# Graph stage: the turn back of tile t+2 issued ahead of the turn of tile t

### What is the reference?

```python
h = ln(x) + segment_sum(ln(x)[src], dst)          # graph layer
z = h @ W.T + b
x = x + gamma * (z - mean) * rsqrt(var + 1e-5) + beta   # statistics over the 1250 rows
flat = ln(x)                                      # mixture
logits = flat @ router_w + router_b               # 16 experts, top 4
...
```

### What does the change do?

`NextNorm.tensor` gets a second hook, `ahead`, that is called before the turn of a tile. The graph stage puts the turn backs there. TensorE's queue is then: turn backs 0 and 1; then the turn back of tile t+2, the turn of tile t, the routing of tile t-1. The instructions and their semaphore waits are the same, only their order in TensorE's queue is another. The mixture stage calls the helper without hooks.

```diff
-    def tensor(self, nc, k, pe, behind=None):
+    def tensor(self, nc, k, pe, behind=None, ahead=None):
 
         for t in range(NT + 1):
+            if ahead:
+                ahead(t)
             if t < NT:
                 pe.wait_ge(self.rows, t + 1)
                 if t >= len(self.banks):
...
                 pe.wait_ge(k.router_in, 48)
                 pe.wait_ge(squared, 3 * DC)
-                for t in range(3):
+                for t in range(2):
                     turn_back(t)
 
-                def back_and_route(t):
-
-                    if t + 3 < NT:
-                        turn_back(t + 3)
-                    route(t)
-
-                nextnorm.tensor(nc, k, pe, back_and_route)
+                def back_ahead(t):
+
+                    if t + 2 < NT:
+                        turn_back(t + 2)
+
+                nextnorm.tensor(nc, k, pe, route, back_ahead)
```

### What does the profiler show before the change?

The page is one execution under the profiler, slowest core; times in us unless marked ns, Lnnn a source line. Parts: engine busy times, 40 slices in busy tenths (PEclk is TensorE's granted clock), DMA queues, the critical chain, the costliest instruction groups (busy, mean ns, idle before and its releaser), DMA issues. The chain is left out here.

```text
span 1650.7 us, 23005 instructions
## 1 busy us (share of the span) xinstructions
PE 1462.0 (89%) x7448; PEld 1103.9 (67%) x7449; DVE 736.8 (45%) x1438; ACT 644.4 (39%) x1118; POOL 353.2 (21%) x339
## 2 busy tenths in 40 slices
PE   5988799769999955799999899996999999989998
PEld 3565455555666634678778778775787788768833
DVE  6978540256000145566765765668541222223300
ACT  0123222414555531576775775764311222221100
POOL 0000000004322364211111111110022546653200
PEclk9999799756999985799999999998899999999999
DMA  3000695033666662042343433460243556654211
GB/s 93 0 0 0 268 409 214 25 108 103 211 204 219 202 203 82 19 67 42 57 70 45 57 57 40 55 153 1 78 99 101 169 193 205 203 182 110 62 31 31
DMA packets 114375, 184.39 MB, mean 112 GB/s; under 512 B 23264, under 2 KB 45792, under 8 KB 114305
## 3 DMA queue, kind: packets, MB, share of 16 engines
q0 software_dynamic: 39952, 72.72, 20.1%
q1 hardware_dynamic: 74333, 110.73, 19.3%
q10 hardware_dynamic: 20, 0.00, 0.0%
HBM read 95.01 MB, written 70.41 MB: 100 GB/s over the span
## 5 line engine op out<-in xcount | busy, mean ns | idle before, releaser
L1223 POOL DMA_DIRECT2D X<-OUTS x70 | 59.3, 848 | 366.7 <-ACT OUTS L1374 301.6
L1287 DVE TENSOR_TENSOR PTL<-turn,PTH 125x1000 fp32r<-125x1000 f32 (+1 forms) x160 | 121.8, 803 | 34.7 <-ACT PTH L1387 34.2
L275 PE MATMUL pA<-hot_src,hot_dst 125*125 125x500 bf16 (+1 forms) x576 | 114.9, 359 | 22.2 <-DVE hot_src L232 22.2
L1266 DVE CUSTOM_DVE_ANT_0 PROB<-score,NM 125x1250 f32<-125x1250 f32 x80 | 116.4, 1455 | 17.2 <-PE score L1469 17.1
L1387 ACT ACTIVATE PTH<-turn 125x1000 fp32r<-125x1000 f32 (+1 forms) x160 | 102.0, 690 | 52.5 <-PE turn L1504 52.2
L1092 PEld LDWEIGHTS mbank<-SLOTST,W 128*128 128x128 f32 x752 | 93.0, 197 | 42.9 <-issue 41.8
L984 DVE SCALAR_TENSOR_TENSOR X<-RES,m_WEIGHT,X 125x512 f32<-125x512 f32 x40 | 30.0, 751 | 200.2 <-DMA RES<-m_rows_out,m_INDEX 199.8
L275 PEld LDWEIGHTS pA<-hot_src,hot_dst 125*125 125x125 bf16 x576 | 74.5, 143 | 60.8 <-DVE hot_src L232 32.2
L1504 PE MATMUL turn<-IDENT,PROB 125*125 125x125 f32 x800 | 106.5, 282 | 9.7 <-DVE PTL L1287 9.0
L1366 ACT ACTIVATE PROB<-PROB,TOP 125x1250 f32<-125x1250 f32 x80 | 107.2, 1340 | 15.5 <-DVE TOP L1266 14.8
L1504 PEld LDWEIGHTS turn<-IDENT,PROB 125*125 125x125 f32 x800 | 99.0, 195 | 18.1 <-issue 17.6
(11 more groups left out here) (375 smaller groups left out, 2897.8 us busy)
## 6 DMA issues: line engine op xcount, KB each, us to landing
X<-OUTS POOLq DMA_DIRECT2D x70, 250.0 KB, 4.0
W<-w SPq DMA_DIRECT2D x32, 512.0 KB, 4.5
WRAW<-out_w POOLq DMA_DIRECT2D x16, 1024.0 KB, 7.0
f_rows_in<-BLANK SPq DMA_DIRECT2D x2, 7424.0 KB, 50.9
m_rows_out<-BLANK SPq DMA_DIRECT2D x1, 14080.0 KB, 38.0
SLOTS<-f_rows_in SPq DMA_DIRECT2D x50, 256.0 KB, 2.7
m_rows_out<-OUT SPq DMA_DIRECT2D x47, 256.0 KB, 3.4
f_rows_out<-BLANK SPq DMA_DIRECT2D x1, 6912.0 KB, 44.7
```

The costliest lines, as they stand in the source:

```text
L275: last = nc.tensor.matmul(blocks5(out), hot_dst[:, s * TP:(s + 1) * TP], five(hot_src[:, s * N + c0:s * N + c0 + w]), start=opening and s ...
L1266: nc.vector.tensor_tensor_reduce(out=five(PROB[u % 3][:, :]), in0=blocks5(score[0:TP, 0:1280]), in1=five(k.NM[:, u % NT, :]), scale=1.0, s ...
L1287: nc.vector.tensor_tensor(pt_tiles(PTL, u, t0, n), turn_tiles(t0, n), pt_tiles(k.PTH, u, t0, n), ALU.subtract).then_inc(prob_low, 1)
```

### How fast was the old version?

| what | value |
|---|---|
| time, median of 3 runs | 1648.8 us (1647.89 to 1652.59) |
| the profiled execution | 1652.42 us, span 1650.7 us |
| busy shares of the span | PE 89%, PEld 67%, DVE 45%, ACT 39%, POOL 21% |
| first turn back, last routing, LG added | from 310.66 us, to 354.7 us, at 354.82 us |
| first instructions of the next stage | 356.2 us |
| granted TensorE clock, mean of the span | 0.931 |

### Faster or slower?

Faster: a run takes 0.61% less time than it did.

The changed kernel takes 1639.03 us (median of 6 runs, 1635.94 to 1640.72) against 1648.43 us (6 runs): 9.4 us less, ratio 0.9939, 95% interval 0.9924 to 0.9954. The profiled execution took 1639.67 us, its span is 1637.9 us. Busy shares of the span: PE 89%, PEld 67%, DVE 45%, ACT 39%, POOL 22%; granted clock 0.937 over the span.

What follows compares the result with a forecast made beforehand. The prediction took a ring between VectorE and TensorE to bound the ten tiles; opening it saves 7 x 0.97 = 6.8 us, so 1648.8 - 7 = 1641.8 us, range 1637.5 to 1647.

Steps and rivals of the forecast that it cites:

- That ring: Ten tiles near 311 to 355 us: VectorE and TensorE wait for each other through TensorE's queue, 4.31 us per tile.
- the seven tiles 3 to 9: Tiles said to go round the ring, each saving TensorE's 0.97 us wait for XN: 6.8 us.
- The period forecast: Steady tiles: the period falls from 4.31 to 3.34 us, TensorE's three pieces 0.69 + 0.84 + 1.81.
- the saving passes through the barrier: End of the stage: all engines wait there and what follows needs the router's logits, so the kernel gains the 7 us.
- The gain from the clock: Same stage: TensorE, nearly without gaps, may rise from 0.50 of its clock, giving 1 to 3 us more.
- The opposing case: Next stage: low clock some 15 us longer relative to its work, costing half of that; time 1649 to 1651 us.

### Why was the forecast right, and where its size was off?

**The main cause, shown.** In the old order the turn back of tile t+2 stood in TensorE's queue behind the turn of tile t, which waits for VectorE's normalised rows, while VectorE could not take up its next tile, and so not give out those rows, without a turn back that stood behind an earlier wait. That ring took 4.31 us per tile. With the turn back ahead of the wait a tile takes 3.37 us, which is TensorE's own work, and the stretch from the first turn back to the logits fell from 44.2 to 36.9 us. TensorE's waits for VectorE's rows fell from 10.3 us in nine waits to 2.6 us in two. The kernel went from 1648.43 to 1639.03 us.

**That a ring and not TensorE's work set the old pace.** The forecast read this from 0.97 us of idle TensorE time before each turn. Two of the routing's four products done twice, as pure extra work for TensorE, test it. In the old order they left the period where it was (4.30 us); the kernel took 2.9 us more, of which 2.5 us are the last three routings, which have no wait to hide in. In the new order the same work cost 0.84 us per tile (4.21 us per tile), and both orders then took the same time within the noise, 1650.73 and 1650.88 us. What the change won was TensorE's idle time, and extra work takes most of it back.

**That the distance of two matters.** With the turn back issued ahead of the turn but only one tile ahead, the kernel took 1661.33 us, 13.5 us more than before the change: all of VectorE's chain and all of TensorE's work then lie in one ring of 5.98 us. "Issue it earlier" would have been the wrong lesson; a turn back must be done by the time VectorE comes for it, and VectorE comes for tile t+1 before it gives out tile t.

**The size.** The forecast took TensorE's idle time before a turn, 0.97 us, for the seven tiles 3 to 9: 6.8 us, rounded to 7, and a time of 1641.8 us. The period forecast, 3.34 us, was measured as 3.37 us, and the stretch lost 7.3 us: the sum was close for the place where the change acts. Seven periods are indeed what changed, from the turn of tile 1 to the turn of tile 8: 348.02 - 317.89 = 30.13 us before, 338.06 - 315.25 = 22.81 us after. Five of the seven became 3.36 or 3.37 us, and so gave 0.94 us each and not 0.97. The first (3.21 us) and the last (2.76 us, with no turn back left to issue) gave more, which the forecast did not count. That the saving passes through the barrier also held: from the logits to the first matmul on the expert weights both kernels take 38.9 us (354.82 to 393.74 us before, 344.86 to 383.78 us after).

**What the sum missed, and what stays open.** The whole kernel gained 9.4 us in one comparison (95% interval 7.6 to 12.5 us) and 8.2 us in another (5.6 to 10.9 us). The second interval holds the stretch's 7.3 us, the first lies just above it. So the kernel may have gained one or two us beyond the stretch, but that is not shown. Part of what differs between profiles lies in code that is the same: the graph stage's first matmul started between 174.4 and 177.7 us in six profiles whatever the order, and the part behind the logits lasted 1290.1 to 1298.5 us. In the first pair of profiles that part is 2.9 us shorter after the change, and 2.2 us of it lie between the first product of the attention stage and the first turn of the last stage (509.9 us before, 507.7 us after; 506.4 to 510.0 us in the other four profiles, the 510.0 in the changed kernel with more routing). One place where the two differ there is the start of the attention stage, with a clock that falls and rises. Its stretches, counted from the same point of the work (20 to 50 us behind the last turns of the mixture stage), in the kernel before and in the changed one; the columns are window, length, busy us and counts of PE, PEld, DVE, ACT and POOL, granted clock, DMA share, GB/s:

```profile
666.30:676.30 10.00, 5.32 (x17) 4.01 (x17) 4.25 (x7) 5.95 (x9) 3.52 (x4) 0.72 0.09 28
676.30:686.30 10.00, 7.22 (x24) 5.85 (x24) 6.44 (x9) 6.08 (x11) 0.00 (x0) 0.50 0.08 26
686.30:696.30 10.00, 9.20 (x63) 8.34 (x61) 7.48 (x11) 5.89 (x9) 0.00 (x0) 0.92 0.00 0
```

```profile
655.80:665.80 10.00, 4.32 (x15) 2.96 (x13) 5.37 (x8) 5.54 (x9) 3.03 (x3) 0.78 0.10 28
665.80:675.80 10.00, 7.76 (x35) 6.68 (x36) 6.71 (x11) 6.71 (x11) 0.00 (x0) 0.71 0.08 26
675.80:685.80 10.00, 9.64 (x71) 8.77 (x70) 9.12 (x15) 7.49 (x12) 0.00 (x0) 1.00 0.00 0
```

The same work meets a clock of 0.50 in the one and of 0.71 in the other. Is this the change's doing, by shifting the work against the clock's changes? The profiles do not say. In the second of these stretches four of six profiles had the higher clock: the changed kernel twice (0.71 and 0.75), the one with a turn back one tile ahead (0.75), and the old order with more routing (0.74). The old order as it was (0.50) and the changed kernel with more routing (0.51) had the lower. So either order occurs with either clock, no run holds all else fixed, and this is left open.

**The gain from the clock that did not come.** The forecast allowed 1 to 3 us if a TensorE without gaps got its full clock within the stage. It did not: between 320 and 340 us TensorE was busy for 19.98 of 20 us with transposes and routing products, at 0.50 (1.2 GHz). The Trainium skill, "TensorE: Matmul & The Clock Gate", in the section on the clock gate, says that sustained activity of TensorE releases the low clock. That TensorE is busy by the profile's count was not enough in this stretch; half of its time are transposes, no run here tells transposes from products, and so it is no test of the page's sentence. The opposing case, that the low clock lasts longer relative to the work and gives the gain back, did not occur either: it rose 43 us after the logits in both kernels.

**The reading that found it.** The Trainium skill, "Perfetto Trace Analysis", in "Optimization Strategy", says to find the gaps of the engine that matters, see what semaphore ends them, and start that dependency sooner; it adds that the same gap repeated over a stretch can mean too few buffers. The first half is what worked. The second was not needed here: the gap of 0.97 us came back with every tile, and it closed with the same two PSUM banks, by order alone. Whether a third bank, with turn backs issued further ahead in the old order, would have closed it too was not tried.

### What carries over to other kernels?

When two engines hand tiles to each other and both show a repeated idle time, walk the ring: what one engine's in-order queue holds back behind a wait can be what the other needs to end that wait. Move ahead only work whose own conditions are already met, by as many tiles as the consumer's lag asks for, here two (one tile ahead cost 13.5 us instead of winning 8 to 9). The gain ends where the next limit begins: here it was 4.31 - 3.37 = 0.94 us per tile, with TensorE's own work the next limit.

### What was unexpected of the hardware?

A stretch in which TensorE was busy for 19.98 of 20 us ran at half clock throughout, in transposes of 125 or 128 columns and routing products of 16. TensorE stands idle for 4.96 us before the first turn back, and how soon the clock falls there differs between executions: in the profile of the changed kernel with more routing the first turn back, at 307.2 us, still had the full clock (four matmuls in 0.78 us), in the first profile of the changed kernel it had already fallen at 308.0 us (1.19 us). And the graph stage's first matmul, behind the same instructions in all six profiles, started anywhere from 174.4 to 177.7 us. That spread of 3.3 us is a third of the gain measured, so a change of this size is better sized in its own stretch than in the whole kernel's time.
